# Eight-core FFT-memory and ternary FFN layer: the inverse transform with its even frequencies split once more

## The edit

The inverse table of the even frequencies is symmetric once more. With the 256 even frequencies ordered as multiples of four first and the others (2 mod 4) behind, output channels e and e + 256 share their sums: the multiples of four enter both with the same sign, the others with opposite signs. So the even part is computed for two blocks of channels instead of four: one half of a bank sums the multiples of four, the other half the 2 mod 4 frequencies, six products each. The odd part stays at 12 products for each of four blocks, now two blocks to a bank. ScalarE copies the second even half to a new tile E1, since a VectorE operation adds the two halves (or subtracts them) into YB, ahead of the addition of x. Blocks of output go in the order 0, 2, 1, 3. The even halves of the tables IH and IL shrink to 256 columns, and the order of the forward table's even columns follows.

```diff
         f = 2 * np.arange(256) + par
+        if par == 0:
+            f = np.concatenate([f[0::2], f[1::2]])
@@
-    IH = at("IH", 128 * K1, [128, 2, 4, 512], BF16)
-    IL = at("IL", 136 * K1, [128, 2, 4, 512], BF16)
+    IH = [at(f"IH{i}", (128 + 2 * i) * K1, [128, 4, 256 * (i + 1)], BF16) for i in range(2)]
+    IL = [at(f"IL{i}", (136 + 2 * i) * K1, [128, 4, 256 * (i + 1)], BF16) for i in range(2)]
+    E1 = at("E1", 134 * K1, [128, 2, TA], F32)
@@
+    INV_ROWS = (0, 2, 1, 3)
@@
+        def inverse_banks(t):
+            for i in range(2):
+                m = NINV * t + 2 * i + 1
+                bank_use(("inve", 2 * t + i), v_ex, m + 1)
+                bank_use(("invo", 2 * t + i), v_y, 2 * m + 2)
@@ VectorE, inverse_out(t), for i in range(NINV)
-                    b = halves(bank("inv", m))
-                    vector.wait_ge(p_inv, m + 1)
+                    even = halves(bank("inve", 2 * t + i // 2))
+                    odd = halves(bank("invo", 2 * t + i // 2))
+                    rows = INV_ROWS[i]
+                    vector.wait_ge(p_inv, NINV * t + 2 * (i // 2) + 1)
                     if m > 0:
                         vector.wait_ge(v_y, 2 * m)
+                    if m >= 2:
+                        vector.wait_ge(d_part[i % 2], 16 * (m // 2))
+                    vector.wait_ge(a_ex, 2 * t + i // 2 + 1)
                     vector.tensor_tensor(
-                        XE[:], XT[t % 3][:, i::4], b[:, 0].unsqueeze(1).to_broadcast([128, 2, TA]), ALU.add,
+                        YB[i % 2][:, 0], even[:, 0], E1[:, i // 2], ALU.add if i % 2 == 0 else ALU.subtract,
+                    ).then_inc(v_ex, 1)
+                    vector.wait_ge(v_ex, m + 1)
+                    vector.tensor_tensor(
+                        XE[:], XT[t % 3][:, rows::4], YB[i % 2][:, 0].unsqueeze(1).to_broadcast([128, 2, TA]), ALU.add,
                     ).then_inc(v_xe, 1)
                     vector.wait_ge(v_xe, m + 1)
-                    if m >= 2:
-                        vector.wait_ge(d_part[i % 2], 16 * (m // 2))
-                    vector.tensor_tensor(YB[i % 2][:, 0], XE[:, 0], b[:, 1], ALU.add).then_inc(v_y, 1)
-                    vector.tensor_tensor(YB[i % 2][:, 1], XE[:, 1], b[:, 1], ALU.subtract).then_inc(v_y, 1)
+                    vector.wait_ge(p_inv, NINV * t + 2 * (i // 2) + 2)
+                    vector.tensor_tensor(YB[i % 2][:, 0], XE[:, 0], odd[:, i % 2], ALU.add).then_inc(v_y, 1)
+                    vector.tensor_tensor(YB[i % 2][:, 1], XE[:, 1], odd[:, i % 2], ALU.subtract).then_inc(v_y, 1)
@@
-                vector.tensor_tensor(IL[:, i], IST[i][:], IH[:, i], ALU.subtract).then_inc(v_il, 1)
+                vector.tensor_tensor(
+                    IL[i][:], IST[i][:, :, 0:256 * (i + 1)], IH[i][:], ALU.subtract,
+                ).then_inc(v_il, 1)
@@ ScalarE
+            def even_copy(t):
+                for i in range(2):
+                    even = halves(bank("inve", 2 * t + i))
+                    scalar.wait_ge(p_inv, NINV * t + 2 * i + 1)
+                    if t > 0:
+                        scalar.wait_ge(v_ex, NINV * (t - 1) + 2 * i + 2)
+                    scalar.copy(E1[:, i], even[:, 1]).then_inc(a_ex, 1)
@@
-                scalar.copy(IH[:, i], IST[i][:]).then_inc(a_ih, 1)
+                scalar.copy(IH[i][:], IST[i][:, :, 0:256 * (i + 1)]).then_inc(a_ih, 1)
@@
                 spectrum_high(t, 0)
+                if t > 0:
+                    even_copy(t - 1)
                 if t + 1 < NT_A:
                     ln_square(t + 1)
@@
+            even_copy(NT_A - 1)
@@ TensorE, inverse(t)
-                for i in range(NINV):
-                    b = halves(take_bank("inv", NINV * t + i))
-                    for par in range(2):
-                        rows = (2 * par, 2 * par + 1, 4 + 2 * par, 5 + 2 * par)
-                        for k, (inv, sp) in enumerate(((IH, LH), (IL, LH), (IH, LL))):
-                            for j in range(4):
-                                mm = tensor.matmul(
-                                    b[:, par], inv[:, par, j, i * 128:(i + 1) * 128], sp[:, rows[j]],
-                                    start=(k == 0 and j == 0), stop=(k == 2 and j == 3))
-                    mm.then_inc(p_inv, 1)
+                def rows_of(dst, par, rows, i):
+                    n = len(rows)
+                    for k, (inv, sp) in enumerate(((IH, LH), (IL, LH), (IH, LL))):
+                        for j, (table, row) in enumerate(rows):
+                            mm = tensor.matmul(
+                                dst, inv[par][:, table, i * 128:(i + 1) * 128], sp[:, row],
+                                start=(k == 0 and j == 0), stop=(k == 2 and j == n - 1))
+                    return mm
+                for i in range(2):
+                    b = halves(take_bank("inve", 2 * t + i))
+                    rows_of(b[:, 0], 0, ((0, 0), (2, 4)), i)
+                    rows_of(b[:, 1], 0, ((1, 1), (3, 5)), i).then_inc(p_inv, 1)
+                    b = halves(take_bank("invo", 2 * t + i))
+                    odd = tuple(enumerate((2, 3, 6, 7)))
+                    rows_of(b[:, 0], 1, odd, i)
+                    rows_of(b[:, 1], 1, odd, i + 2).then_inc(p_inv, 1)
```

More of the change, by code:

```diff
@@ L336, in build_nc @@
         p_inv = sem("p_inv")
+        a_ex = sem("a_ex")
+        v_ex = sem("v_ex")
         v_xe = sem("v_xe")
@@ L400, in build_nc @@
                 if c == 0 and t > 0:
-                    for i in range(NINV):
-                        bank_use(("inv", NINV * (t - 1) + i), v_y, 2 * (NINV * (t - 1) + i) + 2)
+                    inverse_banks(t - 1)
                 if c == 1 and t + 1 < NT_A:
                     bank_use(("st", t + 1), v_var, t + 2)
-        for i in range(NINV):
-            m = NINV * (NT_A - 1) + i
-            bank_use(("inv", m), v_y, 2 * m + 2)
+        inverse_banks(NT_A - 1)
         attention_banks = {u % 8: freed[u] for u in range(len(freed) - 8, len(freed))}
@@ L702, in store_part @@
                     sync.dma_start(
-                        out=part_scr.rearrange("(h c p) t -> c p h t", h=2, p=128)[i][:, :, t * TA:(t + 1) * TA],
+                        out=part_scr.rearrange("(h c p) t -> c p h t", h=2, p=128)[INV_ROWS[i]][:, :, t * TA:(t + 1) * TA],
                         in_=YB[i % 2][:],
```

## The computation

```python
xn = layernorm(x)
q, k, v = (einsum('bsd,ed->bse', xn, W) for W in (Wq, Wk, Wv))
fq, fk, fv = fft(q), fft(k), fft(v)               # over the 1024 channels
mem = cumsum(fk * fv, axis=-2)                    # over the sequence
attn = ifft(mem * conj(fq)).real                  # back to 1024 channels
h = silu(tlin(xn, w1)) * tlin(xn, w2)             # 1024 -> 4096, ternary weights
h = gelu(tlin(h, h1)); h = gelu(tlin(h, h2))      # 4096 -> 4096, twice
return x + attn + tlin(h, w3)                     # 4096 -> 1024
```

## Baseline

| | before |
|---|---|
| time, median of 3 runs | 5150.81 us (5147.59 to 6103.63) |
| the profiled execution's own time | 5146.65 us |
| its span, slowest core | 5145.1 us (cores: 5127.0 to 5145.1) |
| mean granted TensorE clock of each core | 0.994 to 0.995 |
| busy: PE | 5059.7 us, 98% |
| busy: VectorE (DVE), ScalarE (ACT), GpSimd (POOL) | 57%, 21%, 26% |
| inverse matmuls (L1695) | 268.2 to 789.8 us of the span |

### Profiler output for the unedited kernel

One profiled execution on the slowest core, in us unless ns is written; L12 is line 12 of the kernel. 1 busy time (PEld: TensorE's weight loads), 2 busy tenths in 40 slices (PEclk: granted clock), 3 DMA queues, 4 the chain that ended last, 5 costly groups with the idle time before them and its releaser, 6 DMA issues.

```text
span 5145.1 us, 96837 instructions; the slowest of 8 cores (5127.0 to 5145.1 us)
## 1 busy us (share of the span) xinstructions
PE 5059.7 (98%) x40032; PEld 3926.7 (76%) x40032; DVE 2941.6 (57%) x3320; ACT 1092.7 (21%) x1336; POOL 1354.5 (26%) x508
## 2 busy tenths in 40 slices
PE   8899999999999999999999999999999999999999
PEld 3588884444444458678888888888888888888888
DVE  6454547844445456337556576565565765656753
ACT  3222211232332321101221121112211211122121
POOL 0111104511111110116436300264263002633630
PEclk9999999999999999999999999999999999999999
DMA  5971116688888884244444544544445445444444
GB/s 148 144 120 44 41 48 215 231 286 272 281 276 272 281 269 155 104 144 155 148 154 151 171 162 157 179 149 151 153 149 173 160 161 176 149 156 148 153 151 148
DMA packets 217058, 872.44 MB, mean 170 GB/s; under 512 B 15920, under 2 KB 99888, under 8 KB 142640
## 3 DMA queue, kind: packets, MB, share of 16 engines
q1 hardware_dynamic: 179072, 703.19, 41.0%
q0 software_dynamic: 37552, 163.07, 12.5%
HBM read 728.31 MB, written 188.22 MB: 178 GB/s over the span
## 4 chain that ended last, share of the span: by engine, by line
PE 84%; DMA 8%; DVE 4%; issue 2%; ACT 1%; POOL 1%; DVEq 0%; SPq 0%; ACTq 0%; POOLq 0%
PE ps L1835 49%; PE ps L1817 11%; PE ps L1681 9%; PE ps L1771 8%; DMA HRAW<-h1c 4%; PE ps L1747 2%; PE ps L1792 2%; PE ps L1695 2%; DVE MADE L1284 1%; DMA HRAW<-h2c 1%; ACT CHUNK L1543 1%; DMA w1b<-w1c 1%; DMA XT<-x_ds 1%; DMA hmix<-MADE 1%; DMA y<-STG 1%
## 5 line engine op out<-in xcount | busy, mean ns | idle before, releaser
L1835 PE MATMUL ps<-HL,SLAB 128*128 128x256 bf16 x23040 | 2521.1, 273 | 12.0 <-DVE STG L1369 12.0
L1835 PEld LDWEIGHTS ps<-HL,SLAB 128*128 128x128 bf16 x23040 | 2256.9, 98 | 275.9 <-issue 12.5
L1316 DVE TENSOR_TENSOR REG<-REG,ps 128x1024 f32<-128x1024 f32 x816 | 956.5, 1214 | 720.9 <-PE ps L1835 656.8
L1035 POOL TENSOR_TENSOR TMP<-REG 128x2048 f32<-128x2048 f32 x126 | 580.4, 4608 | 2035.7 <-DVE HL L1304 1182.0
L1817 PE MATMUL ps<-XG,SLABG 128*128 128x256 bf16 x5376 | 587.4, 273 | 0.0
L1817 PEld LDWEIGHTS ps<-XG,SLABG 128*128 128x128 bf16 x5376 | 526.0, 98 | 61.1
L1601 ACT CAST HL<-TMP 128x2048 bf16<-128x2048 f32 x126 | 239.0, 1897 | 1403.4 <-PE ps L1835 1124.0
L1771 PE MATMUL ps<-ACTH,CHUNK 128*128 128x512 bf16 x2048 | 526.4, 379 | 7.9 <-DVE ACTL L1250 6.1
L1771 PE MATMUL ps<-ACTL,CHUNK 128*128 128x512 bf16 x2048 | 526.2, 379 | 0.0
L1304 DVE TENSOR_TENSOR HL<-TMP,HL 128x2048 bf16<-128x2048 f32 x126 | 364.2, 2891 | 227.1 <-ACT HL L1601 227.1
L1035 POOL TENSOR_TENSOR TMP<-TMP,REG 128x2048 f32<-128x2048 f32 x90 | 447.0, 4967 | 13.2 <-POOL TMP L1035 0.4
(11 more groups left out here) (151 smaller groups left out, 3526.4 us busy)
## 6 DMA issues: line engine op xcount, KB each, us to landing
SLAB<-hmix SPq DMA_DIRECT2D x312, 1024.0 KB, 5.0
hmix<-MADE POOLq DMA_DIRECT2D x64, 1280.0 KB, 13.1
HRAW<-h1c SPq DMA_DIRECT2D x64, 1024.0 KB, 9.2
HRAW<-h2c SPq DMA_DIRECT2D x64, 1024.0 KB, 9.2
SLABG<-gmix SPq DMA_DIRECT2D x60, 1024.0 KB, 5.0
SLAB<-w3b SPq DMA_DIRECT2D x56, 1024.0 KB, 4.9
hmix<-CHUNK POOLq DMA_DIRECT2D x96, 256.0 KB, 12.9
gmix<-GMADE POOLq DMA_DIRECT2D x8, 2560.0 KB, 14.1
```

The source lines that it names most:

```text
L1035: gpsimd.tensor_tensor(TMP[m % 2][:], a, REG[st.src][:, b], ALU.add if sg > 0 else ALU.subtract,).then_inc(g_sum, 1)
L1316: vector.tensor_tensor(blk, blk, part, ALU.add if sg > 0 else ALU.subtract).then_inc(v_out, 1)
L1835: mm = tensor.matmul(dst, SLAB[buf][:, o, kc, :], HL[st.use % 3][:, k, kc], start=(k == 0 and kc == 0), stop=(k == 1 and kc == KC - 1))
```

## On the chip

The edit hardly moved the run time (-0.41%).

The changed kernel takes 5131.12 us (median of six executions, 5126.23 to 5134.51). Its ratio to the kernel before is 0.9959, with a 95% interval of 0.9944 to 0.9974: 0.41% less, some 21 us of 5150. The ratios here leave out executions in which the cores of a die ran at a lower clock. Run again later, the changed kernel stood at 0.9956 [0.9943, 0.9970].

The account below looks back on a forecast made before the run. TensorE was taken to set the time where the change acts, with few waits. Removed matmuls (21.0 us) and the shorter low table (1 us) sum to 22 us, from near 5149 us to 5127 us, between 5118 and 5138.

Parts of the forecast that it names:

- main term: Inverse in attention: 24 fewer matmuls in each of eight tiles, 192 in all at 0.109 us each, save 21.0 us.
- half-speed matmuls at the start of the last inverse: Start of the last inverse, after TensorE's wait: these matmuls, 0.21 us each, stay, since as many come first.
- The shorter low table: Low part of the even table: one of two 2.29 us subtractions gets about 1.1 us shorter; counted as 1 us.
- the one on VectorE: Inverse output blocks: one more operation of about 0.42 us each, 1.7 us a tile, has slack; store's wait harmless; counted nothing.
- The strongest way to the other side: Inverse: VectorE's longer chain keeps banks, holding TensorE 3 to 4 us per tile; some 5155 us, 0.1% slower; no separate chance.

## Looking back

### Why the prediction was right in its main term and wrong in a smaller one

The main cause of the measured outcome is the matmul count. The change takes the inverse from 96 to 72 matmuls in each of eight tiles. The forecast took them off the path whole, 192 x 0.109 = 21.0 us, since TensorE waits only a few times in attention (for the low table, for GpSimd's sums in the second tile and for the last LL). From the first projection to the last inverse matmul the mean of the cores fell from 610.1 to 590.1 us. With the 192 matmuls put back (the even sums computed twice) and all else of the change kept, that stretch was 610.7 us and the kernel took 1.0014 of the time before; with 192 fewer still (the low-table products left out) it was 568.7 us. Steps of 20.0, 20.6 and 21.4 us stand against the 21.0 of the forecast: the term holds in both directions, within 1 us. Equal counts differ between profiles by as much: 587.9 to 590.4 us in four profiles with the count of the changed kernel and its banks.

That the half-speed matmuls at the start of the last inverse stay, as many as before, was right in kind but not in number. TensorE waits 5.1 us there, and in the changed kernel the granted clock of the next stretch was low again:

```profile
759.00:763.00 4.00, 3.60 (x18) 2.56 (x19) 0.42 (x2) 0.37 (x1) 0.00 (x0) 0.57 0.00 0
763.00:769.00 6.00, 6.00 (x56) 5.38 (x56) 3.64 (x9) 0.37 (x1) 0.00 (x0) 1.00 0.12 44
```

These are windows of its slowest core, with the granted clock third from the end: 0.57 of full speed, near the lower level of 1.2 GHz, then 2.4 GHz. It was 0.50 for the first 5 us of that inverse before the change. On the slowest cores 25 matmuls ran at half speed before and 17 after, and over the cores 0 to 26 and 17 to 23. By an estimate from their starts, half speed cost about 1.5 us before and 2.0 us after on the mean of the cores, so it took little from the gain.

The shorter low table was counted as 1 us. The wait on it fell from 7.75 to 6.5 us, 1.3 us, and the first projection came 1.5 us earlier on the mean (0.7 in a second profile). Whether this lasts could not be shown: with the table's subtraction done twice, the wait grew by 0.5 us and the whole kernel, at 5125.35 us, was not seen to be slower.

The step that failed is the one on VectorE. Its one more operation of 0.42 us for each output block, and the store's wait now ahead of it, were said to have slack and counted as nothing. Inside attention that was right: with the added operation done three times, attention took 587.9 us, no longer than in the changed kernel. At the end of attention it was wrong. The argument looked at slack within a tile and at banks, but behind the last inverse there is no projection to hide VectorE's work, and in the code the loads of the gates wait for its last store. The change leaves two blocks to finish in place of one, with one operation more in each. VectorE ends 4.7 us after the first gate matmul in place of 1.9 on the mean, the first slab load comes 3.5 us later, and the gates went from 226.3 to 228.6 us (229.2 in a second profile). TensorE's waits in the gates grew by 2.0 us, half of that on slabs. So in place of nothing the term cost about 2.3 us.

That VectorE's late end is the cause is supported but not settled. With each odd sum in a bank of its own, so that VectorE ended at 3.3 us, the gates took 227.9 us, but their waits on slabs did not get shorter (1.5 us, against 1.1 in the changed kernel). With the added operation done three times, so that VectorE ended at 6.7 us, the gates took 228.3 us and did not grow further.

The strongest way to the other side, banks held by VectorE's longer chain for 3 to 4 us in each tile, did not come: one wait of 0.3 us on one of the eight cores. It is real, though, once more banks are taken: with a bank of its own for each odd sum, TensorE lost 0.6 to 3.0 us on seven of eight cores to exactly this wait, in the one tile where a store was slow.

The sum was 22 us, and the measured ratio of 0.9959 is 21 us of 5150 (interval 13 to 29). By stages the mean of the cores gained 1.5 us ahead of the first projection (1 forecast), 20.0 in attention (21 forecast), lost 2.3 in the gates (0 forecast) and gained 1.0 behind them (0 forecast): 20.2 in all. That the total came so close to the forecast is in part luck: the 0.5 us more ahead of attention and the 1.0 us behind the gates, both within the spread between profiles, hide nearly half of the 3.3 us by which attention and the gates fell short. The forecast of 5127 us stands 4 us under the median of 5131.12. The gain is far under 2% but it is no zero: the interval excludes 1.

### What to carry to other kernels

Where the profile shows TensorE without gaps, count a removed matmul at the distance between starts (here 0.109 us for 256 columns), not at its duration in the rows (0.273 us); groups of two products for one sum cost nothing extra here. Price helper engines twice: in the steady tiles, where their slack counts, and at the end of the stage, where the next stage's loads can wait for their last store. A signal that covers two output blocks at once cost nothing in the middle of this loop; at its end VectorE was left with two blocks to finish.

### What the hardware did that was not expected

XE, VectorE's addition of x (128x512 float32), took 0.69 us in each of its 32 executions before. In the changed kernel its inputs are both in SBUF (XT and YB; one was in PSUM before), and some take 1.71 to 2.12 us. Each of those lies beside an addition of GpSimd; GpSimd and VectorE of the changed kernel's slowest core:

```profile
280.39 2.35 POOL L954 TENSOR_TENSOR XF<-XF 128x1024 f32<-128x1024 f32 x1 [21.02 <-ACT XF L1438]
```

```profile
278.85 0.69 DVE L1184 TENSOR_TENSOR XE<-XT,YB 128x512 f32<-128x512 f32 x1
...
281.17 2.12 DVE L1184 TENSOR_TENSOR XE<-XT,YB 128x512 f32<-128x512 f32 x1
```

GpSimd's addition ends at 282.74 and XE at 283.29, 0.55 us later, not much less than the 0.69 us that a whole XE takes alone: VectorE got little done until the other was through. Of the 32 on this core, six took 1.7 us or more and four about 0.85, 29.3 us in all against 21.9. In the kernel before, with one input in PSUM, 56 XE on the eight cores lie wholly inside such an addition of GpSimd, and none took more than 0.69 us. By the Trainium skill, "GPSIMD Engine Reference", section "1. Specifications", GpSimd's SBUF interfaces are shared with VectorE, and a VectorE instruction with two SBUF inputs contends there. The trace agrees: 2.12 us beside GpSimd, 0.69 us alone. No wait of TensorE goes back to it here: in the last tile, where VectorE's end counts, GpSimd is idle and XE takes 0.69 us.
